# Two cross attentions, a self attention and two expert layers on 8 cores: the front's order, the unused matmuls, and the third attention's masks and score banks set anew

**Profiler page.** One profiled execution on the slowest core, in us unless ns is written; L12 is line 12 of the kernel. 1 busy time (PEld: TensorE's weight loads), 2 busy tenths in 40 slices (PEclk: granted clock), 3 DMA queues, 4 the chain that ended last, 5 costly groups with the idle time before them and its releaser, 6 DMA issues.

```text
span 137.0 us, 2991 instructions; the slowest of 8 cores (133.6 to 137.0 us)
## 1 busy us (share of the span) xinstructions
PE 118.9 (87%) x1152; PEld 68.8 (50%) x1152; DVE 75.2 (55%) x213; ACT 74.8 (55%) x178; POOL 36.7 (27%) x67
## 2 busy tenths in 40 slices
PE   7789988869978799788889899986778999899992
PEld 2569432422333254354454499623234454499992
DVE  1403776988799434249943485726889412442222
ACT  4363796997698951157681076024066572088930
POOL 8994939999940000200000100110000000100000
PEclk9975799997799999999999999999999999999999
DMA  4678984000223999940000000000000000000000
GB/s 124 133 113 198 277 266 153 5 0 0 100 80 75 158 294 352 370 157 5 0 5 0 0 0 5 0 0 0 2 0 5 0 5 0 0 0 5 2 0 19
DMA packets 7326, 9.95 MB, mean 73 GB/s; under 512 B 648, under 2 KB 4624, under 8 KB 7312
## 3 DMA queue, kind: packets, MB, share of 16 engines
q1 hardware_dynamic: 7312, 9.76, 25.8%
HBM read 9.30 MB, written 0.46 MB: 71 GB/s over the span
## 4 chain that ended last, share of the span: by engine, by line
PE 44%; issue 23%; DVE 17%; ACT 8%; DMA 3%; POOL 2%; SPq 1%; POOLq 0%; DVEq 0%; ACTq 0%
PE PS L1191 8%; PE PS L1200 7%; DVE mst L731 6%; PE PS L1077 5%; PE PS L925 4%; PE PS L1027 4%; DMA pack_keys<-in_keys 3%; PE PS L977 3%; ACT prob L539 3%; PE PS L1052 3%; DVE mst L733 2%; PE PS L940 2%; POOL rs L393 2%; PE PS L935 2%; DVE XB L821 1%
## 5 line engine op out<-in xcount | busy, mean ns | idle before, releaser
L539 ACT ACTIVATE prob<-PS 128x512 f32<-128x512 f32 x56 | 30.6, 596 | 14.0 <-PE PS L1052 13.6
L925 PE MATMUL PS<-warm 128*128 128x512 bf16 x105 | 29.0, 398 | 1.6 <-POOL warm L411 0.9
L393 POOL TENSOR_TENSOR rs<-veps,minus_half 128x1 f32<-128x1 f32 (+1 forms) x5 | 2.9, 578 | 75.9 <-DVE veps L657 75.9
L731 DVE TENSOR_REDUCE mst<-PS 128x2 bf16<-128x1024 f32 x16 | 19.0, 1227 | 3.1 <-PE PS L1027 3.0
L925 PEld LDWEIGHTS PS<-warm 128*128 128x128 bf16 x105 | 10.5, 105 | 11.6 <-issue 2.5
L1077 PE MATMUL PS<-prob,Vop 128*9 128x128 f32 (+1 forms) x320 | 16.0, 328 | 0.2 <-ACT prob L539 0.2
L577 ACT ACTIVATE hid<-PS,w1s 128x128 f32<-128x128 f32 x48 | 12.9, 384 | 0.4 <-PE PS L1191 0.3
L1052 PE MATMUL PS<-Qop,Kop 64*128 64x128 bf16 (+1 forms) x160 | 11.3, 243 | 2.1 <-ACT prob L539 2.0
L1027 PE MATMUL PS<-Kop,Qop 64*128 64x512 bf16 (+1 forms) x64 | 10.7, 371 | 2.4 <-DVE mst L731 1.3
L1200 PE MATMUL PS<-w2s,hid 128*128 128x128 f32 x96 | 12.6, 277 | 0.0
L1191 PE MATMUL PS<-xT,w1s 128*128 128x128 f32 x96 | 12.5, 277 | 0.0
(11 more groups left out here) (173 smaller groups left out, 156.8 us busy)
## 6 DMA issues: line engine op xcount, KB each, us to landing
w1s<-in_w SPq DMA_DIRECT2D x1, 2064.0 KB, 10.9
w2s<-in_w SPq DMA_DIRECT2D x1, 2048.0 KB, 16.2
w1s<-in_w SPq DMA_DIRECT2D x1, 1032.0 KB, 10.4
w2s<-in_w SPq DMA_DIRECT2D x1, 1024.0 KB, 12.6
Kop<-kept_k SPq DMA_DIRECT2D x12, 64.0 KB
pack_middle_rows<-in_middle_rows SPq DMA_DIRECT2D x1, 520.0 KB, 10.4
pack_middle<-in_middle SPq DMA_DIRECT2D x1, 448.0 KB, 8.7
kept_k<-kparts SPq DMA_DIRECT2D x1, 384.0 KB, 2.3
```

Source lines behind the costliest of these rows:

```text
L539: S.activation(prob[:, u % 2, (2 * k + s % 2) * BANK:(2 * k + s % 2 + 1) * BANK], PS[:, score_place(s), :], ACT.Exp, scale=a.exp_scale).th ...
L731: V.tensor_reduce(mst[:, g, b, ROW_MAX:P:HALF], PS[:, at:at + 2, :], AX.X, ALU.max).then_inc(a.turn_done, 1)
L925: mm(PS[:, bank, :], repeated(P), repeated(BANK), start=True, stop=True)
```

**Old kernel.**

| | us |
|---|---|
| median of 3 runs | 140.01 (139.59 to 140.31) |
| the profiled execution's own time | 138.76 |
| its span (first to last instruction of the slowest core) | 137.0 |
| TensorE matmul busy | 118.9 (87%) |
| VectorE busy | 75.2 (55%) |
| ScalarE busy | 74.8 (55%) |
| GpSimd busy | 36.7 (27%) |
| unused matmuls, 105 of them | 29.0 |

**Computes.**

```python
x = x + L0_xattn(layernorm(x), ctx, key mask, ...)   # q and k normalised per head (8 wide), 16 heads
x = x + L0_ffn(layernorm(x), ...)                    # self attention, norm, 8 experts (256 wide), top 2, norm
x = x + L1_xattn(layernorm(x), ctx, ctx, mask[s, t]) # mask per query and key
x = x + L1_ffn(layernorm(x), ...)                    # 8 experts (512 wide), top 1

def L1_xattn(query, key, value, mask, ...):
    q, k, v = (projections of query, key, value to 16 heads of 8, with biases)
    logits = where(mask[:, None], MASK_FILL, einsum('bhsd,bhtd->bhst', q, k))
    attn = einsum('bhst,bhtd->bhsd', softmax(logits), v) / sqrt(8)
    return einsum('bhsd,hdo->bso', attn, Wo) + bo
```

**Change tried.**

- The front. The folding of the weights reads the centring matrix with a stride instead of waiting for a rearranged copy, both folded biases come from one matmul, and the value products of the first attention go ahead of the keys' variances. The projection of the third attention's keys (`project(2, 0, ...)`) moves behind the first attention, with its copy on ScalarE; its splitting on GpSimd moves behind the second attention's operands. `bv2` goes to a later load, and the mask's loads go behind `first_rows`.
- GpSimd fills two rows of `Kop[2]` with constants instead of adding a column to all of it.
- ScalarE moves three pieces of the first attention ahead of the load of its exponential table.
- The unused matmuls get new counts and places: at the front, in the turn steps (just after a turn's bank is free), at the tails and around the norms.
- The third attention. Mask products go out per bank, each as its bank comes free, ahead of the wait for the rows; the scores 12 to 15 go to banks 0, 1, 4 and 5, of which 0 and 1 are those of finished maxima. The value steps are set anew.

```diff
+FRONT_FILLS = (9, 0, 2, 0, 0, 0, 0, 3, 0, 5, 6, 0)
+PIECES_FIRST = 3
+TAIL_FILLS = ((0, 0, 0), (0, 1, 1), (0, 2, 0))
+NORM_FILLS = ((10, 3, 5), (11, 0), (14, 2, 7), (11, 2))
-WARM_FIRST, WARM_HEADS, WARM_QUERIES, WARM_MAXIMA, WARM_END = 7, 7, 3, 2, 2
-WARM_NORM, WARM_NORMS, WARM_TURN, WARM_PARTS = 8, 12, 2, 5
...
         TURNS_MADE = ((7, 8, 9, 10, 12, 13, 15, 16, 18, 19, 21, 22, 23, 23, 24, 24),
                       (4, 7, 8, 8),
-                      (4, 5, 7, 9, 11, 12, 12, 12))
+                      (4, 5, 7, 9, 11, 11, 12, 12))
...
-                       (0, 0, 0, 2, 3, 4, 5, 8))
+                       (0, 0, 0, 2, 4, 4, 5, 8))
...
-                     (8, 11, 16, 16))
+                     (7, 11, 16, 16))
...
-        def score_place(s):
+        def score_place(i, s):
 
+            if i == 2 and s in FREE_BANKS:
+                return FREE_BANKS[s]
             return (4, 5, 7)[s % 3]
 
-        TOKENS_EARLY, WARM_VALUES = 2, 1
-        FILLED = {(0, 1): 2, (1, 1): 3}
+        TOKENS_EARLY = 2
+        FILLS = {(0, 0): 3, (0, 2): 3, (0, 5): 1, (0, 6): 1, (0, 9): 3, (0, 11): 1, (0, 15): 1, (1, 0): 2, (1, 2): 2, (1, 4): 1, (2, 1): 3, (2, 2): 4}
         VALUE_BANK = (6, 6, 6, 3)
-        TOKEN_BANK = (0, 1, 2, 6)
+        TOKEN_BANK = ((0, 1, 2, 6), (0, 1, 2, 6), (2, 7, 0, 1))
+        FREE_BANKS = {12: 0, 13: 1, 14: 4, 15: 5}
...
@@ GpSimd
-            G.tensor_scalar(Kop[2][:], Kop[2][:], special[0][:], None, ALU.add).then_inc(k2_blank, 1)
+            for j in range(2):
+                row = HALF * j + ROW_MAX
+                G.memset(Kop[2][row:row + 1, :, :].bitcast(F32), TWO_OF_MINUS_ONE).then_inc(k2_blank, 1)
...
+            norm_rs(N[1])
+
             a = A[2]
+            pool.wait_ge(A[1].parts_ready[1], 1)
             pool.wait_ge(k2_full, 1)
@@ ScalarE
-            act.wait_ge(A[2].proj_ps[0], 1)
-            S.activation(kfull2[:], PS[:, 6, :], ACT.Identity, bias=pack["bk2"]).then_inc(k2_full, 1)
             middle_part(0, 0)
             high_part_normed(1)
 
+            act.wait_ge(dve_const, 4)
+            pieces(0, 0, PIECES_FIRST)
             S.activation(unused[:], eps[:, 0:1], ACT.Exp)
-            act.wait_ge(dve_const, 4)
             attention(0)
+            act.wait_ge(A[2].proj_ps[0], 1)
+            S.activation(kfull2[:], PS[:, 3, :], ACT.Identity, bias=pack["bk2"]).then_inc(k2_full, 1)
@@ TensorE, fold
-                mm(PS[:, 2 + kq, 0:D], pack[w], cmat_first[:], start=True, stop=True)
-                mm(PS[:, 2 + kq, D:D + 1], cmat_first[:], pack[b], start=True, stop=True).then_inc(fold_ps[kq], 1)
+                last = mm(PS[:, 2 + kq, 0:D].rearrange("p (h d) -> p h d", d=DH), pack[("wk0T", "wq0T")[kq]], by_head(cmat),
+                          start=True, stop=True)
+                if kq:
+                    pe.wait_ge(cmat_ready, 1)
+                    last = mm(PS[:, 3, D:D + 2], cmat_first[:], packs["fold"][:, P + 2 * D:P + 2 * D + 2], start=True, stop=True)
+                last.then_inc(fold_ps[kq], 1)
@@ TensorE, turn_step
+                keep_warm(FILLS.get((i, n), 0), at + 1)
@@ TensorE, score_step
-                pe.wait_ge(a.turn_done, TURNS[i].index(("rows", g, 0)) + 1)
-                banks = [score_place(s) for s in (2 * n, 2 * n + 1)]
-                for s in (2 * n, 2 * n + 1):
-                    if s >= 3:
-                        pe.wait_ge(a.exp_done, s - 2)
+                banks = [score_place(i, s) for s in (2 * n, 2 * n + 1)]
+                kt = t * a.tiles
+                if i != 2 or t == 0 and MASKS_AFTER_ROWS:
+                    pe.wait_ge(a.turn_done, TURNS[i].index(("rows", g, 0)) + 1)
+                for s, bank in zip((2 * n, 2 * n + 1), banks):
+                    earlier = [m for m in range(s) if score_place(i, m) == bank]
+                    if earlier:
+                        pe.wait_ge(a.exp_done, earlier[-1] + 1)
+                    elif bank < 4:
+                        pe.wait_ge(a.turn_done, len(TURNS[i]) - (bank < 2))
                     else:
-                        bank_left(i, score_place(s))
-                kt = t * a.tiles
-                if a.mask == "full":
-                    for bank in banks:
+                        bank_left(i, bank)
+                    if a.mask == "full":
                         mm(PS[:, bank, :].rearrange("p (k a q) -> p k a q", k=a.tiles, a=a.pairs), identb[:],
                            mask_kq[:, kt * P:(kt + a.tiles) * P].rearrange("p (k q) -> p k q", q=P)
                            .unsqueeze(2).to_broadcast([P, a.tiles, a.pairs, P]), start=True, stop=False, skip_group_check=True)
+                pe.wait_ge(a.turn_done, TURNS[i].index(("rows", g, 0)) + 1)
@@ TensorE, the program
             pe.wait_ge(warm_ready, 1)
-            keep_warm(WARM_FIRST)
+            keep_warm(FRONT_FILLS[0])
             pe.wait_ge(loaded["fold"], 16)
-            pe.wait_ge(cmat_ready, 1)
             fold(0)
+            keep_warm(FRONT_FILLS[1])
             fold(1)
+            keep_warm(FRONT_FILLS[2])
             pe.wait_ge(loaded["keys"], 16)
             project_centred(0, ctxT, SK)
+            keep_warm(FRONT_FILLS[3])
             turn(N[0])
+            keep_warm(FRONT_FILLS[4])
+            pe.wait_ge(loaded["first"], 16)
+            value_products(0, ctxT, 2)
+            keep_warm(FRONT_FILLS[5])
             pe.wait_ge(loaded["by_head"], 16)
             head_variances(0, SK)
+            keep_warm(FRONT_FILLS[6])
             pe.wait_ge(turned, 1)
             project_centred(1, xT, SQ)
-            pe.wait_ge(loaded["first"], 16)
-            value_products(0, ctxT, 2)
+            keep_warm(FRONT_FILLS[7])
             turn_deviations(0, SK)
+            keep_warm(FRONT_FILLS[8])
             head_variances(1, SQ)
-            pe.wait_ge(loaded["middle"], 16)
-
-            project(2, 0, ctxT, SK, 6)
+            keep_warm(FRONT_FILLS[9])
             turn_deviations(1, SQ)
-            keep_warm(WARM_HEADS)
+            keep_warm(FRONT_FILLS[10])
+            keep_warm(FRONT_FILLS[11])
             pe.wait_ge(select_ready, 24)
 
             pe.wait_ge(dev_ready[1], 1)
-            pe.wait_ge(k2_full, 1)
...
             attention(0)
-            keep_warm(WARM_NORM)
+            project(2, 0, ctxT, SK, 3)
+            keep_warm(NORM_FILLS[0][0])
             turn(N[1])
```

More of the change, by code:

```diff
@@ L3 @@
 from contextlib import ExitStack
+import struct
 F32 = mybir.dt.float32
@@ L39 @@
 LOWEST = -3.0e38
-WARM_FIRST, WARM_HEADS, WARM_QUERIES, WARM_MAXIMA, WARM_END = 7, 7, 3, 2, 2
-WARM_NORM, WARM_NORMS, WARM_TURN, WARM_PARTS = 8, 12, 2, 5
+TWO_OF_MINUS_ONE = struct.unpack("f", struct.pack("I", 0xBF80BF80))[0]
+FRONT_FILLS = (9, 0, 2, 0, 0, 0, 0, 3, 0, 5, 6, 0)
+PIECES_FIRST = 3
+TAIL_FILLS = ((0, 0, 0), (0, 1, 1), (0, 2, 0))
+NORM_FILLS = ((10, 3, 5), (11, 0), (14, 2, 7), (11, 2))
 ISQ = DH ** -0.5
 PACKS = (
-    ("fold", (("cmat", P), ("wk0T", D), ("bk0", 1), ("wq0T", D), ("bq0", 1), ("ident", P))),
+    ("fold", (("cmat", P), ("wk0T", D), ("wq0T", D), ("bk0", 1), ("bq0", 1), ("ident", P))),
     ("keys", (("ctxT", SK),)),
@@ L52 @@
     ("first", (("wv0", D),)),
-    ("first_rows", (("bv0", D), ("bv2", D))),
+    ("first_rows", (("bv0", D),)),
     ("middle", (("wk2", D), ("wv2", D), ("wo0", D), ("wk1", D), ("wq1", D), ("wv1", D),
                 ("wo1", D))),
-    ("middle_rows", (("bo0", D), ("bv1", D), ("bo1", D), ("bo2", D), ("affine0", D), ("affine1", D), ("affine2", D),
+    ("middle_rows", (("bv2", D), ("bo0", D), ("bv1", D), ("bo1", D), ("bo2", D), ("affine0", D), ("affine1", D), ("affine2", D),
                      ("affine3", D), ("gateB0", E), ("gateB1", E))),
@@ L172, in build @@
         attT = sb("attT", [P, SQ])
-        folded = [sb("folded_k", [P, D + 1]), sb("folded_q", [P, D + 1])]
+        folded = [sb("folded_k", [P, D]), sb("folded_q", [P, D + 2])]
+        centred_bias = [folded[1][:, D + kq:D + kq + 1] for kq in range(2)]
         centred = [sb("centred_k", [P, SK]), sb("centred_q", [P, SQ])]
@@ L213, in build @@
         wT = sb("wT", [E, P])
-        pack = {}
+        pack, packs = {}, {}
         for group, names in PACKS:
             tile = sb(f"pack_{group}", [P, sum(w for _, w in names)])
-            pack[group] = tile
+            pack[group] = packs[group] = tile
             at = 0
@@ L333, in build @@
         TURNS = [turns(i) for i in range(3)]
-        def score_place(s):
+        MASKS_AFTER_ROWS = False
+        def score_place(i, s):
+            if i == 2 and s in FREE_BANKS:
+                return FREE_BANKS[s]
             return (4, 5, 7)[s % 3]
-        TOKENS_EARLY, WARM_VALUES = 2, 1
-        FILLED = {(0, 1): 2, (1, 1): 3}
+        TOKENS_EARLY = 2
+        FILLS = {(0, 0): 3, (0, 2): 3, (0, 5): 1, (0, 6): 1, (0, 9): 3, (0, 11): 1, (0, 15): 1, (1, 0): 2, (1, 2): 2, (1, 4): 1, (2, 1): 3, (2, 2): 4}
         VALUE_BANK = (6, 6, 6, 3)
-        TOKEN_BANK = (0, 1, 2, 6)
```

(82 more changed lines are left out.)

**After the run.** Change in run time: -2.4%.

The changed kernel takes 136.72 us (median of 4 runs, 136.65 to 136.91) where the kernel before took 140.16 us (median of 4 runs beside it); the ratio is 0.976, with a 95% interval of 0.973 to 0.980. The execution that was profiled took 136.91 us against 138.76 before. In three of the experiments four or six cores ran at a granted clock of 0.81 from 80 to 87 us on, which lengthens their spans by some 6 us; of those cores only the stretches ahead of 55 us are compared.

The account below looks back on a forecast made before the run. TensorE was taken to bound the front, and exponentials waiting for masks and queued scores the third attention's end; the rest stays bound as it is. 1.2 + 1.4 + 0.3 - 0.2 = 2.7 us, 140.0 to 137.3 us, range 135.2 to 139.4.

Parts of the forecast that it names:

- The front's new order: Front, before the first attention: value products into the wait for the squares, projection behind the first attention; gain 1.2 us.
- The projection's wait for a later load: Front: the 1.68 us projection for the third attention waits for a later load ahead of turning the query deviations.
- its rival: Norm fills overrun, early value products delay key variances by 1.7 us, third attention gains little: 141.0 us; chance of slower 0.07.
- What was put down as an extra: Front: a gain of more than 1.2 us if the new unused matmuls hold TensorE's clock; no size given.
- only moves earlier: First attention: paced by VectorE's maxima, it only moves earlier; no term in the sum.
- The third attention: forecast 1.4 us: Third attention's end: free banks and masks ahead let the last three exponential pairs follow at 1.09 us; 1.4 us taken.
- TensorE's queue: Third attention: TensorE's own masks, scores and values end later than the exponentials, so 1.4 of 1.85 us is taken.
- the 1.85 forecast for it: Third attention: full gain of 1.85 us if the last exponentials end near 111.3 instead of 113.15 us.
- Fewer unused matmuls at the attentions' ends and in the second attention: Attentions' tails and second attention: fewer unused matmuls give 0.3 us.
- Overruns of unused matmuls at the norms: Norms: longer runs of unused matmuls and the moved projection may cost 0.2 us.

**Why the time came out near the forecast, and where its reasons failed.**

**The main cause of the measured 140.16 to 136.72 us** is TensorE's clock on the cores that set the end. The time is the span of the slowest core plus some 1.8 us, and before, five of eight cores of the traced execution took 15.0 to 16.2 us for the front (from the keys' projection to VectorE's first maximum), at the lower clock for much of it, while three took 13.0; after, seven took 13.2 to 13.6 and one 14.2. The unused matmuls in the waits do that, together with the order that they were laid out for: with those of the front and of the first attention set back and all else changed, all eight cores took 15.3 to 17.7 us, and the first attention 35.0 to 37.1 us instead of 33.4 to 34.2. With those of the first attention alone set back, every core held the front, but four of eight took 35.9 to 36.1 us for the first attention and the kernel 139.22 us. With the unused matmuls alone in the old order, five cores of eight held the full pace. A second gain is the third attention, 22.8 to 21.2 us; its part alone in the kernel before measured 21.33. Some 1.1 us of added time in the other stretches eats up most of that: on core 0, at full clock both times, the whole change is worth 0.3 us (133.6 to 133.3).

**The sum on one core.** Core 1 had a span of 136.9 us before and 133.5 after. In stages: the keys' projection starts 0.35 us earlier (6.51 to 6.16), the front is 2.71 shorter, the first attention 0.85 longer, the second 0.16 longer, the first experts 0.06 longer, the third attention 1.56 shorter, the end 0.08 longer: -0.35 - 2.71 + 0.85 + 0.16 + 0.06 - 1.56 + 0.08 = -3.47. That this is also the difference of the medians is chance, as core 1 was not the slowest in either trace.

**The front's new order: forecast 1.2 us, worth nothing.** The prediction said that moving the value products and the third attention's projection off the chain shortens the front by 1.2 us, and more if the unused matmuls hold the clock. At equal clock the front takes 13.0 us before and 13.2 to 13.5 after. The step that failed is the order's term; it was added up from rows of a core that ran at a mean clock of 0.74, so that it counted the clock's cost as the work's: the value products take 1.91 us there and 1.05 at full clock, the projection for the third attention 1.68 and 1.10. The projection's wait for a later load, which the prediction counted on, shows no idle time on that core either. At full clock the value products were not on the chain at all: the turning of the key deviations behind them still waited 0.23 us for ScalarE. Moved ahead of the keys' variances, they put these off by 0.69 us and the turning by 0.62, most of which is made up behind it; the first maximum starts at 19.40 us instead of 19.17. So the delay of the variances, which the prediction had in its rival, comes at full clock too. What was put down as an extra is the gain, 2 to 3 us on the slow cores. The Trainium skill ("TensorE: Matmul & The Clock Gate", section "What's actually happening") says that throttled is the array's default state and that activity releases it. The traces agree: the granted clock is 0.50 or 1.00 there, the same eight matmuls take 1.86 us on one core and 1.04 on another, and with the waits filled seven of eight cores held the front's pace, with them empty none did.

**The first attention: forecast "only moves earlier", 0.8 us longer.** At full clock it went from 32.66 us to between 33.4 and 33.5, a cost that the prediction put at nothing. Of this, 0.34 us comes with the third attention's part alone, which puts a second wait into each score step of the other attentions (in the first steps the exponentials fall back by 0.10 us each; no run has the wait alone); 0.2 us is ScalarE's table load between its pieces (33.2 to 33.3 with the load back in its old place); the unused matmuls account for some 0.1 us (32.74 with them alone). The rest, 0.1 to 0.2 us, is not assigned.

**The third attention: forecast 1.4 us, measured 1.5 to 1.6.** This term held in size and in its main mechanism: masks ahead of the rows and free banks let the last exponentials follow each other with 0.20 us between them instead of 0.61. TensorE's queue took its share at another place than forecast. The exponentials end 3.42 us behind the start of the last row addition instead of 5.56, which is 2.14 us and more than the 1.85 forecast for it; but that row addition starts 0.55 us later, as its turn now stands behind masks and scores on TensorE. Behind the exponentials, up to the norm's reciprocal root, the time stayed the same (4.3 us).

**The small terms.** Fewer unused matmuls at the attentions' ends and in the second attention were to gain 0.3 us, but the second attention became 0.16 longer; with the third attention's part alone in the kernel before it was already 0.2 to 0.3 longer, probably by the same second wait. Overruns of unused matmuls at the norms were to cost 0.2 us; the first experts became 0.06 us longer and the end 0.06 to 0.08 on cores 0 to 3.

So the forecast of 137.3 us lies 0.6 us from the measured time by luck, as terms offset each other: an order that gave nothing, a clock that gave more than was counted, and 0.8 us of cost that was not seen. The rival that the prediction named, early value products on a clock that stays low (141.0 us), is near what the kernel shows with the unused matmuls of front and first attention set back (142.0 us at the lowest).

**What stays open.** The profiled executions differ by 1.85 us (138.76 to 136.91), the medians by 3.4. The profiled execution of before was one of its shorter ones, and the longer ones left no trace by stage. They left the spans and the mean clock of each core: in six further executions of 139.6 to 140.4 us the slowest core spans 137.8 to 138.6 us at a mean clock of 0.963 to 0.988, where all four executions after have a slowest core of 134.9 to 135.1 us. That fits the lower clock as the cause of the rest; in which stretch it fell is not shown. Nor is it shown by how much the new order adds to the unused matmuls: with them alone in the old order one execution of four took 136.50 us, the other three 138.0 to 139.6.

**What to carry to other kernels.**

When a kernel runs on several cores, compare one stretch across all of them before costing it: if the same matmuls take 1.04 us on one core and 1.86 us on another, the term is the clock's, and moving work around will not save it. A wait that an order creates on TensorE has a second price, the pace of what follows, so that the order and the unused matmuls that fill its waits have to be judged together; here the order without them was worse than the old one (142.0 us at the lowest against 140.16). Added waits on TensorE may not be free either: with one more per score step the first attention took 0.34 us longer.

**What I had not expected of the hardware.**

Which cores fall to the lower clock differs between runs of nearly the same program: in the traced execution of the kernel before three cores held the pace in the front, with four unused matmuls more six did, and over 31 executions of the kernel before 0 to 5 of eight cores span 134.8 us or less. A core's mean granted clock can read 1.000 (core 1 before) while its matmuls take nearly twice as long.

In the changed kernel cores 4 to 7 took 20.7 to 20.8 us for the stretch behind the third attention's norm, cores 0 to 3 19.6; it is 1.1 us that the change doesn't explain, as the kernel before took 19.5 to 19.6 on every core. Core 5's last part has a mean granted clock of 0.87, the part ahead of it 1.00; the record has 0.81 for 7 us from 124 us on, on cores 4 to 7 alike:

```profile
120.00:124.00 4.00, 4.00 (x38) 3.98 (x37) 0.70 (x2) 3.23 (x14) 0.00 (x0) 1.00 0.00 0
124.00:135.00 11.00, 8.71 (x64) 8.23 (x63) 2.40 (x7) 4.28 (x17) 0.00 (x0) 0.87 0.02 7
```

That it takes the whole die does not hold for other traces: with four unused matmuls taken back, cores 0, 1, 6 and 7 had 0.81 from 81 to 82 us on while cores 2 to 5 kept 1.00, and with the third attention's part alone in the kernel before only cores 4 and 5 had it, from 125 us on. No run here was made to find what sets it off.
